# A wait ahead of each gather, on the gather three places earlier, in a two-layer image kernel

## The chip, the cores and the metric

The kernel runs on one core of a Trainium2 chip. The metric is the device time of one execution in microseconds; the median of three timed runs of the kernel before is 800.18 us. Five engines work side by side: TensorE (PE in the profile, with its weight loads shown apart as PEld), VectorE (DVE), ScalarE (ACT), GpSimd (POOL) and SyncE (SP). They meet only through semaphores. Sixteen DMA engines move data between the memory and the engines' own memory (SBUF).

## The reference, cut to what matters

The input is one image of 256 channels and 96x96 points, all float32. Two layers follow one another. The first ends in `x1 = x + value + value * mask`. The second normalises `x1` in groups of channels and then samples the projected image at four learned places ("heads") for each point, each by bilinear interpolation, and adds the four up with softmax weights:

```python
proj = einsum('bchw,oc->bohw', x, Wc) + bc
flows = einsum('bchw,koc->kbohw', x, Woff) + boff      # 4 heads, an offset (x, y) for each point
weights = softmax(einsum('bchw,kc->bkhw', x, Wwt) + bwt, axis=1)
feats = grid_sample_bilinear_zeros(proj, grid + flows)  # 4 neighbours for each head and point
out = x + einsum('kbohw,bkhw->bohw', feats, weights)
```

## The kernel before

Sampling is linear, so the kernel samples the unprojected `x1` and projects afterwards. The first layer and the making of `x1` take the first 300 us. While `x1` is made it is turned to points x channels and stored as `table` in the memory: a row of the table has 512 floats (a point and the one below or above it), and two rows on end, 1024 floats or 4 KB in one piece, are the four neighbours that one point and head needs.

The second layer cuts the 9216 points into 72 tiles of 128 points (`NT = 72`), and these into 36 pairs (`PAIRS`). One **gather** (L1034) is an indirect DMA that GpSimd issues: for one tile and one head it reads, for each of the 128 points, the 4 KB at the row that `index` names, and puts them into `quad[u][k]`, [128, 1024] float32. Rows out of bounds are left out. There are 72 x 4 = 288 gathers, in the order tile by tile, head by head. The buffers are a ring of `DEPTH = 5` tiles (`u = t % 5`), so 20 gathers fit, and GpSimd waits before a gather of tile t until VectorE has used that head's buffer of tile t - 5 (semaphore `added`). At each gather's end its own semaphore `landed[u][k]` is raised by 16; GpSimd issues one gather after another and doesn't wait for any to land.

For each tile TensorE adds up six or seven of the sixteen neighbours into PSUM, by matmuls with diagonal weights that ScalarE writes (`combine`, L1394; `diags`, L1264). Ahead of a head's first matmul it waits for `landed` of that head. VectorE adds the other ten or nine (`add`, L1190), the two tiles of a pair in turns, and the first add of a tile waits until `combine` of that tile has ended (semaphore `combined`). So VectorE has a buffer's last word: the sum of a pair is then turned (`transpose`, L1406), copied by ScalarE (L1277), projected (L1418 and L1420), added to `x1` (L1198) and written out by SyncE (256 KB for each pair, L1006). On TensorE the order is written out: combine(2p), project(p-2), combine(2p+1), two `flows` (the offsets of tiles 20 ahead, L1361), transpose(p-1). VectorE also makes the places and weights of later tiles between its adds (`locate`, `soften`, `weigh`).

GpSimd does nothing else in this part; behind its gathers nothing is queued but the next gathers. SyncE's queue holds only the output writes.

Of the kernel before, what the change touches and what calls it, by code (L numbers as in the profile page):

```python
# [41 lines left out]
HEADS = 4  # L42
# [98 lines left out]
def build(nc, x, WqT, bq, WvT, bv, WpT, bp, out):  # L141
# [7 lines left out]
    with ExitStack() as ctx:  # L149
# [3 lines left out]
        def sem(name):  # L153
            return ctx.enter_context(nc.semaphore(name))
# [19 lines left out]
        def column(name, n=1):  # L174
            if name not in col:
                col[name] = (sum(w for _, w in col.values()), n)
            a, w = col[name]
            return small[:, a:a + w]
# [12 lines left out]
        with ExitStack() as c0:  # L191
# [18 lines left out]
            with ExitStack() as c1:  # L210
# [59 lines left out]
                with nc.Block(no_gpsimd_drain=True) as block:  # L270
                    @block.sync
                    def _(sp):
                        n = HW // PIECES
                        for t in range(CB):
                            for i in range(PIECES):
                                sp.dma_start(xs[:, t, i * n:(i + 1) * n], x_c[t][:, i * n:(i + 1) * n]) \
                                    .then_inc(x_landed[t][i], 16)
                                if t == 0 and i == 0:
                                    sp.dma_start(group[:, :], k_["group"]).then_inc(c_landed, 16)
                                    sp.dma_start(ident[:, :], k_["ident"]).then_inc(c_landed, 16)  # L280
                        sp.dma_start(wv[:, :, :], WvT.rearrange("(t p) n -> p t n", p=P)).then_inc(w_landed, 16)
                        sp.dma_start(column("bvp"), bv).then_inc(w_landed, 16)
                        sp.dma_start(ana[:, :, :], k_["ana"].bitcast(BF16)).then_inc(ana_landed, 16)
                        sp.dma_start(identb[:, :], k_["identb"].bitcast(BF16)).then_inc(bq_landed, 16)
                        sp.dma_start(wq_in, WqT.rearrange("(t p) n -> p t n", p=P)).then_inc(bq_landed, 16)
                        sp.dma_start(wp[:, :, :], WpT.rearrange("(t p) n -> p t n", p=P)).then_inc(bq_landed, 16)
                        sp.dma_start(pick[:, :, :], k_["pick"].bitcast(BF16)).then_inc(bq_landed, 16)
                        for r in range(3):
                            sp.dma_start(bq3[r:r + 1, :], bq.rearrange("(a n) -> a n", a=1)).then_inc(bq_landed, 16)
                        sp.dma_start(column("eye3")[0:3, :], k_["ident"][0:3, 0:3]).then_inc(bq_landed, 16)  # L290
                        sp.wait_ge(bq_landed, 16 * 8)
                        sp.wait_ge(ana_landed, 16)
# [552 lines left out]
            with ExitStack() as c3:  # L845
# [29 lines left out]
                PAIRS = NT // 2  # L875
                DEPTH = 5

                ON_DVE = [[(k, q) for k in range(HEADS) for q in range(n[k])] for n in ((3, 3, 2, 2), (3, 2, 2, 2))]
                ON_PE = [[(k, q) for k in range(HEADS) for q in range(4) if (k, q) not in mine] for mine in ON_DVE]
                ND = [len(mine) for mine in ON_DVE]  # L880
                NP = [len(mine) for mine in ON_PE]
# [72 lines left out]
                landed = [[sem(f"landed{i}_{k}") for k in range(HEADS)] for i in range(DEPTH)]  # L954
# [16 lines left out]
                def added_by(t, n):  # L971

                    return (t // 2) * len(TURNS) + TURNS.index((t % 2, n)) + 1

                def last_of_head(t, k):
                    return max(n for n, (head, _) in enumerate(ON_DVE[t % 2]) if head == k)

                def landings(t):
                    return 16 * (t // DEPTH + 1)
# [5 lines left out]
                with nc.Block(no_gpsimd_drain=True) as block:  # L985
# [24 lines left out]
                    @block.gpsimd  # L1010
                    def _(pool):
                        nc.gpsimd.memset(zeros, 0.0).then_inc(zeros_ready, 1)
                        pool.wait_ge(grid_landed, 32)
                        nc.gpsimd.tensor_scalar(bias_row[:, FLOWS], bias_row[:, FLOWS], W / (W - 1.0), 0.0, ALU.mult, ALU.add) \
                            .then_inc(bias_row_ready, 1)
                        with pool.Fori(0, X_ROUNDS) as j:
                            for u in range(SLOTS):
                                pool.wait_ge(y_ready, j * SLOTS + (u + 1))
                                pool.sem_inc(y_seen, 1)
                                nc.gpsimd.tensor_tensor(x1_ring[u], xs[:, :, ds(j * (SLOTS * CHUNK) + u * CHUNK, CHUNK)],  # L1020
                                                        x1_ring[u], ALU.add).then_inc(x1_ready, 1)

                        for u in range(len(stored)):
                            pool.wait_ge(stored[u], 64 * (NCH // len(stored)))
                        pool.wait_ge(edges_stored, 32)
                        for t in range(NT):
                            u = t % DEPTH
                            if t in FIRST:
                                pool.wait_ge(index_ready, GROUP_OF[t] + 1)
                            for k in range(HEADS):  # L1030
                                if t >= DEPTH:

                                    pool.wait_ge(added, added_by(t - DEPTH, last_of_head(t - DEPTH, k)))
                                nc.gpsimd.indirect_dma_start(quad[u][k], None, table,  # L1034
                                                             bass.IndirectOffsetOnAxis(ap=index[:, t, k:k + 1], axis=0),
                                                             bounds_check=HW + W - 1, oob_is_err=False) \
                                    .then_inc(landed[u][k], 16)

                    @block.vector
                    def _(dve):  # L1040
# [131 lines left out]
                        def add(p, i, n):  # L1172
                            t = 2 * p + i
                            u = t % DEPTH
                            k, q = ON_DVE[i][n]
                            if n == 0:
# [289 lines left out]
```

## Time and profile before

| what | value |
|---|---|
| median of 3 timed runs | 800.18 us (796.23 to 804.17) |
| the profiled execution, its own time | 801.77 us |
| its span in the profile | 800.0 us |
| busy: PE / DVE / POOL / ACT | 632.7 / 575.0 / 394.1 / 351.6 us |
| all DMA traffic | 168.57 MB |
| moved by GpSimd's gathers (queue 0) | 126.06 MB |

The profile is one execution on the chip. Times of rows count from the start of its span. In rows of the timeline the first number is the start in us, the second the duration in us, then come engine, line, operation, the tiles written and read, the number of instructions, and in brackets the engine's idle time before it and what ended that. A line with "DMA" and 40 digits shows the busy share of the 16 DMA engines in 40 equal slices of a window, in tenths. An interval between two gathers is called a pitch below.

### The profile page before, as it was taken

To read this page: it belongs to the slowest core of one execution; us is meant where nothing else is said; L and a number is where in the kernel's file an instruction comes from. 1 tells how busy PE (TensorE), PEld (TensorE's weight loads), DVE (VectorE), ACT (ScalarE), POOL (GpSimd) and SP (SyncE) were. 2 spreads that over 40 slices of the span, in tenths; PEclk is the share of its full clock that TensorE was granted. 3 is DMA by queue.
4 is the path that set the end of the run, shared out by engine and by line. 5 is a ranking of instruction groups with operands and counts; after the bars stand their busy time and mean duration, and the time that the engine had idled before them with its cause. 6 is when DMAs were issued, how large, how long until landed. Compare 5 with 4: busy or idle time off the path is not lost.

```text
span 800.0 us, 11424 instructions
## 1 busy us (share of the span) xinstructions
PE 632.7 (79%) x3216; PEld 507.9 (63%) x3216; DVE 575.0 (72%) x1253; ACT 351.6 (44%) x823; POOL 394.1 (49%) x384
## 2 busy tenths in 40 slices
PE   0399898899867469679887888897889598786695
PEld 0243684777745368568766776685768486575584
DVE  7899894899968864458746775694586656685576
ACT  0188664565617655134424342443244155243330
POOL 0110661244319826566555655665754655755550
PEclk9999999899998965689988988899969889988798
DMA  9700001111118995677789888988977988976651
GB/s 344 305 0 0 1 0 34 40 39 39 30 33 266 341 337 173 176 259 248 259 295 345 283 287 297 352 283 338 336 271 253 370 258 316 313 239 225 219 170 53
DMA packets 76809, 168.57 MB, mean 211 GB/s; under 512 B 14254, under 2 KB 43346, under 8 KB 76638
## 3 DMA queue, kind: packets, MB, share of 16 engines
q0 software_dynamic: 43488, 126.06, 46.8%
q1 hardware_dynamic: 33278, 41.99, 15.0%
q8 instruction: 20, 0.33, 0.2%
q14 instruction: 23, 0.19, 0.1%
HBM read 168.01 MB, written 28.51 MB: 246 GB/s over the span
## 4 chain that ended last, share of the span: by engine, by line
PE 28%; DVE 15%; another core or an unknown queue 12%; issue 8%; ACT 4%; SPq 2%; DMA 2%; POOL 0%; DVEq 0%; POOLq 0%; ACTq 0%
PE ps L1394 14%; DVE ps L1190 11%; PE ps L1418 5%; PE ps L1361 3%; PE ps L1420 2%; ACT v L1264 2%; DMA table<-stage 2%; SPq L999 1%; PE ps L1406 1%; SPq L1001 1%; DVE sums L1190 1%; PE ps L1316 1%; DVE mask L1190 0%; ACT stage L1232 0%
## 5 line engine op out<-in xcount | busy, mean ns | idle before, releaser
L1190 DVE SCALAR_TENSOR_TENSOR ps<-v,weights,ps 128x256 f32<-128x256 f32 x451 | 191.3, 482 | 129.5 <-remote 118.1
L1034 POOL DMA_INDIRECT v<-table,index x204 | 201.8, 989 | 152.6 <-DVE ps L1190 82.3
L1394 PE MATMUL ps<-v 128*128 128x256 f32 x642 | 174.6, 417 | 30.5 <-issue 23.1
L1394 PEld LDWEIGHTS ps<-v 128*128 128x128 f32 x642 | 128.5, 208 | 58.3 <-issue 34.4
L1264 ACT ACTIVATE v<-ident,weights 128x128 f32<-128x128 f32 x468 | 140.2, 388 | 17.9 <-remote 16.5
L1418 PE MATMUL ps<-sample,wps 128*128 128x256 f32 x144 | 50.4, 485 | 22.4 <-ACT sample L1277 22.4
L1277 ACT COPY sample<-ps 128x512 f32<-128x512 f32 x18 | 10.5, 584 | 127.7 <-remote 101.7
L1190 DVE SCALAR_TENSOR_TENSOR ps<-x_ring,weights,ps 128x256 f32<-128x256 f32 x84 | 40.5, 482 | 35.1 <-remote 27.2
L1277 ACT COPY mask<-ps 128x512 f32<-128x512 f32 x18 | 10.5, 586 | 118.8 <-PE ps L1406 61.5
L809 PE MATMUL ps<-wq,high 128*128 128x256 f32 x288 | 62.6, 310 | 0.0
L1034 POOL DMA_INDIRECT x_ring<-table,index x42 | 41.5, 989 | 32.0 <-DVE ps L1190 20.6
L1420 PEld LDWEIGHTS ps<-v,bias 128*128 128x128 f32 x288 | 50.5, 219 | 5.9
L429 ACT ACTIVATE a_ring<-xs,small 128x768 f32<-128x768 f32 (+1 forms) x48 | 48.5, 1023 | 12.7 <-POOL t_ring L419 6.4
L755 POOL TENSOR_TENSOR lows<-s_ring,high 128x512 fp32r<-128x512 f32 x18 | 26.6, 1480 | 54.3 <-DVE high L647 54.3
L1418 PEld LDWEIGHTS ps<-sample,wps 128*128 128x128 f32 x144 | 33.7, 252 | 31.0 <-ACT sample L1277 25.9
L1418 PE MATMUL ps<-mask,wps 128*128 128x256 f32 x144 | 42.3, 421 | 13.8 <-issue 9.3
L1034 POOL DMA_INDIRECT stage<-table,index x42 | 41.6, 989 | 19.2 <-issue 10.2
L711 ACT ACTIVATE sq_ring<-ps 128x1024 f32<-128x1024 f32 x36 | 36.6, 1021 | 31.8 <-PE ps L797 31.8
L419 POOL TENSOR_SCALAR t_ring<-a_ring,small 128x768 f32<-128x768 f32 x24 | 24.7, 1030 | 52.4 <-DVEq L361 39.9
L1361 PEld LDWEIGHTS ps<-wps,xs 128*128 128x128 f32 x288 | 45.6, 234 | 6.1 <-issue 3.5
L1420 PE MATMUL ps<-v,bias 128*128 128x128 f32 x288 | 49.4, 300 | 0.0
L809 PEld LDWEIGHTS ps<-wq,high 128*128 128x128 f32 x288 | 46.5, 200 | 0.0
(170 smaller groups left out, 1194.3 us busy)
## 6 DMA issues: line engine op xcount, KB each, us to landing
table<-stage SPq DMA_DIRECT2D x72, 256.0 KB, 3.1
xs<-in_x_dram SPq DMA_DIRECT2D x12, 768.0 KB, 12.8
out_dram<-mask SPq DMA_DIRECT2D x18, 256.0 KB
out_dram<-ob SPq DMA_DIRECT2D x18, 256.0 KB
syn_ring<-const_syn POOLq DMA_DIRECT2D x18, 192.0 KB, 2.7
v<-table,index POOLq DMA_INDIRECT x204
ana<-const_ana SPq DMA_DIRECT2D x1, 2304.0 KB, 20.6
x_ring<-table,index POOLq DMA_INDIRECT x42
```

What stands on the lines that cost most here:

```text
L419: nc.gpsimd.tensor_scalar(t_ring[u][:, :], a_ring[u][:, :], column("less_mn")[:, t:t + 1], column("sc")[:, t:t + 1], ALU.add, ALU.mult).th ...
L429: S.activation(a_ring[u][:, :], xs[:, t, ds(j * (2 * QCH) + u * QCH, QCH)], ACT.Abs, scale=column("rstd")[:, t:t + 1], bias=column("nmr")[ ...
L711: S.activation(sq_ring[cb][:, :, :], ps[:, 2 * cb:2 * cb + 2, :], ACT.Square, scale=1.0 / HW).then_inc(sq_ready, 1)
L755: nc.gpsimd.tensor_tensor(lows[u][:, 0, :], s2_ring[u][0][:, :], high[u][:, 0, :].bitcast(F32), ALU.subtract).then_inc(low_ready[0], 1)
L809: m = T.matmul(o, (high, lows)[f][u][:, kb, i * P:(i + 1) * P], wq[:, w, kb, :], start=False, stop=kb == CB - 1 and (f, w) == PASSES[-1])
L1034: nc.gpsimd.indirect_dma_start(quad[u][k], None, table, bass.IndirectOffsetOnAxis(ap=index[:, t, k:k + 1], axis=0), bounds_check=HW + W - ...
L1190: V.scalar_tensor_tensor(to, quad[u][k][:, q * C:(q + 1) * C], weights[:, t, k, q:q + 1], before, ALU.mult, ALU.add).then_inc(added, 1)
L1264: S.activation(diag[t % DIAGS][n], ident[:, :], ACT.Copy, scale=weights[:, t, k, q:q + 1]) \
L1361: m = T.matmul(ps[:, flow_bank(g), i * NFLOW:(i + 1) * NFLOW], xs[:, kb, t * P:(t + 1) * P], wps[:, kb, C:NPROJ], start=kb == 0, stop=kb = ...
L1394: m = T.matmul(ps[:, PE_SUM[i], 0:C], diag[t % DIAGS][n], quad[u][k][:, q * C:(q + 1) * C], start=n == 0, stop=n == NP[i] - 1)
L1418: T.matmul(o, wps[:, kb, cb * P:(cb + 1) * P], sample[p % 2][:, kb, :], start=kb == 0, stop=False)
L1420: m = T.matmul(o[:, i * P:(i + 1) * P], bias[:, cb * P:(cb + 1) * P], diag_sum[(2 * p + i) % DIAGS], start=False, stop=i == 1)
```

## The change

Ahead of each gather GpSimd now also waits until the gather three places earlier has landed (all 16 steps of its semaphore). The rest is as before, the wait on `added` included.

```diff
                 PAIRS = NT // 2
                 DEPTH = 5
+
+                IN_FLIGHT = 3
...
                             for k in range(HEADS):
+                                ahead = t * HEADS + k - IN_FLIGHT
+                                if ahead >= 0:
+                                    pool.wait_ge(landed[ahead // HEADS % DEPTH][ahead % HEADS], landings(ahead // HEADS))
                                 if t >= DEPTH:
 
                                     pool.wait_ge(added, added_by(t - DEPTH, last_of_head(t - DEPTH, k)))
```

`landings(t)` is the value that `landed` has once tile t's gather is there: `16 * (t // DEPTH + 1)`.

## Rows read from the trace of the kernel before

**Rows 1.** Busy time of the engines in four stretches; last: PE clock, DMA share, GB/s.

```profile
302.70:328.50 25.80, 20.59 (x79) 17.76 (x80) 6.94 (x43) 7.57 (x28) 19.94 (x20) 0.63 0.73 215
328.50:387.00 58.50, 48.46 (x226) 40.75 (x225) 38.42 (x108) 22.19 (x72) 31.65 (x32) 0.85 0.72 235
387.00:732.00 345.00, 286.20 (x1370) 241.55 (x1369) 229.76 (x613) 135.11 (x438) 206.65 (x209) 0.88 0.85 298
732.00:774.00 42.00, 35.79 (x169) 31.01 (x169) 28.81 (x71) 16.21 (x53) 26.68 (x27) 0.85 0.71 207
```

**Rows 2.** Waits from 310 to 780 us: us in total, times, longest.

```profile
DVE ps L1190 <- remote: 145.4, 18, 19.4
...
POOL v L1034 <- DVE ps L1190: 82.3, 52, 5.6
```

**Rows 3.** Timeline of GpSimd, one round of sixteen gathers in the middle stretch.

```profile
493.10 0.99 POOL L1034 DMA_INDIRECT x_ring<-table,index  x1 [4.47 <-DVE ps L1190]
495.45 0.99 POOL L1034 DMA_INDIRECT stage<-table,index  x1 [1.36 <-DVE ps L1190]
...
499.87 0.99 POOL L1034 DMA_INDIRECT v<-table,index  x1 [0.30 <-issue]
...
514.12 0.99 POOL L1034 DMA_INDIRECT v<-table,index  x1 [0.30 <-issue]
519.58 0.98 POOL L1034 DMA_INDIRECT v<-table,index  x1 [4.47 <-DVE ps L1190]
```

**Rows 4.** Timeline around that round's end: tile 29 on TensorE, pair 14 on VectorE.

```profile
506.25 2.75 PE L1394 MATMUL ps<-stage,v 128*128 128x256 f32 x12
...
517.13 0.49 DVE L1190 SCALAR_TENSOR_TENSOR ps<-x_ring,weights,ps 128x256 f32<-128x256 f32 x1 [6.84 <-remote]
...
518.31 0.48 DVE L1190 SCALAR_TENSOR_TENSOR ps<-v,weights,ps 128x256 f32<-128x256 f32 x1
```

**Rows 5.** Timeline at four other places: gathers with few others under way, an output write.

```profile
413.57 0.98 POOL L1034 DMA_INDIRECT v<-table,index  x1 [4.54 <-DVE ps L1190]
639.93 0.99 POOL L1034 DMA_INDIRECT v<-table,index  x1 [0.58 <-DVE ps L1190]
...
641.32 0.37 SPq L1006 DMA_DIRECT2D out_dram<-ob  x1
...
643.78 0.99 POOL L1034 DMA_INDIRECT v<-table,index  x1 [2.87 <-issue]
...
757.13 0.98 POOL L1034 DMA_INDIRECT x_ring<-table,index  x1 [4.42 <-DVE ps L1190]
...
772.95 0.99 POOL L1034 DMA_INDIRECT v<-table,index  x1 [0.30 <-issue]
```

**Rows 6.** DMA in slices of 0.25 us: windows from 411, 636, 757 and 770 us.

```profile
DMA  9989764210000000095688952099488998498755
...
DMA  9999989889999984996778977895237988995496
...
DMA  0000000786642000894552299486779697798756
...
DMA  8648943499487798887994424130000000000000
```

**Rows 7.** The last store of the table, GB/s (slices of 0.2 us from 295), first gather.

```profile
297.57 0.74 SPq L1001 DMA_DIRECT2D table<-stage  x1
...
GB/s 323 328 358 364 313 307 364 333 323 415 348 312 307 307 348 338 328 333 307 369 359 353 358 251 62 26 20 26 26 20 26 10 0 0 0 0 0 0 0 0
...
302.70 1.11 POOL L1034 DMA_INDIRECT v<-table,index  x1 [17.42 <-issue]
```

**Rows 8.** DMA queues from 387 to 732 us: packets, MB, share of 16 engines.

```profile
q0 software_dynamic: 29952, 95.57, 79.1%
q1 hardware_dynamic: 7072, 6.82, 5.6%
```

**Rows 9.** Timeline at the end: the last pair's adds on VectorE.

```profile
783.26 6.75 DVE L1190 SCALAR_TENSOR_TENSOR ps<-v,weights,ps 128x256 f32<-128x256 f32 x17
```

## The prediction

> **What bounds the kernel now.** I read the busy table by stretches first, because the change touches only the gathers. They are issued from 302.7 to 773 us in four stretches of 20, 32, 209 and 27 [rows 1]. In the long middle stretch 209 gathers take 345 us, one in 1.65 us. A pair of tiles is 8 gathers, so 345 us are 26.1 pairs; each costs 286.2 / 26.1 = 11.0 us of matmul time, 8.8 us of VectorE and 5.2 us of ScalarE, out of 13.2 us. No engine is full there, and the DMA engines are 85% busy. So something goes round in a circle, and the next view is GpSimd's timeline. It shows the circle: a round of sixteen gathers from 493.10 to the next round's 519.58, 26.5 us [rows 3]. The first four come slowly, the rest at the engine's own pitch, (514.12 - 499.87) / 11 = 1.295 us. Then GpSimd stands still: its ring of 20 buffers is full, and it waits for VectorE to use a buffer five tiles back; such waits sum to 82 us for one family of the buffers alone [rows 2].
>
> Why is VectorE late? The waits put 145 us of its idle time, in 18 pieces, on a "remote" releaser that the profile can't name [rows 2]. One piece can be seen: tile 29's last matmuls end at 506.25 + 2.75 = 509.0, but VectorE's first add of that tile starts at 517.13 [rows 4]. TensorE's signal was held for 8 us, and came 3.0 us after the round's last gather was issued at 514.12 [rows 3]. The trace doesn't say what holds it. What it says is the shape: a burst of gathers 1.295 us apart, signals held until the burst is over, then a pause of 5.46 us between gathers (514.12 to 519.58), then the next burst.
>
> **What the change removes, adds and moves.** It removes nothing and moves nothing; it adds one wait ahead of 285 gathers. Behind GpSimd's wait only later gathers are queued; TensorE waits for their landing, VectorE for TensorE. With the wait, three gathers go round: a gather may start when the one three ahead has landed and GpSimd has woken, so the mean pitch is (time from issue to landing + waking) / 3, or 1.295 us if that is more.
>
> Waking: VectorE's fifth add of pair 14 (the third for tile 28's head 0, which frees that buffer) starts at 518.31, lasts 0.48 and so ends at 518.79 [rows 4]; the gather that waited for it starts at 519.58 [rows 3]. That is 0.79 us.
>
> Landing has no row of its own, so I bound it by when a gather's packets stop. The gather issued at 413.57 [rows 5] is alone; its packets run from 415.25 to 417.25 [rows 6], so the last goes 3.7 us after issue. What follows the last packet I take from the table's last store: its packets stop at 301.4 and the first gather starts at 302.70; less 0.79 for waking, the landing was seen at 301.9, 0.5 us after the packets [rows 7]. So alone: 4.2 us. The other end is a gather with others and an output write beside it: issued at 639.93, with a write at 641.32, and the next gather only at 643.78 [rows 5]. The DMA share dips at 643.0 and stays high until about 645.1, before the next gather's packets can come [rows 6]: 5.2 + 0.5 = 5.7 us. Where many rows of the table are out of bounds, at the image's two ends, gathers are smaller: the one of 757.13 sends until 760.25 [rows 5, 6], so 3.1 + 0.5 = 3.6 us alone; the very last, of 772.95, with two others ahead of it, until about 777.0, so 4.0 + 0.5 = 4.5 us.
>
> Which value? There is one output write for every 8 gathers, and 3 are under way when it comes. I take 5 gathers of 8 at the lower end and 3 at the upper: (5 x 4.2 + 3 x 5.7) / 8 = 4.76 us in the middle, (5 x 3.6 + 3 x 4.5) / 8 = 3.94 us at the ends. The pitches are (4.76 + 0.79) / 3 = 1.85 us, and (3.94 + 0.79) / 3 = 1.58 us.
>
> Does it bite where the old wait didn't? Twelve of a round's sixteen gathers are issued 1.295 us apart; three such steps are 3.9 us, less than 4.2 + 0.79. So nearly every one of these is held. The DMA engines are not the limit: 79.1% of 345 us for 209 gathers is 1.31 us each, 5.6% for 26 output writes 0.74 us each [rows 8], together 1.31 + 0.74 / 8 = 1.40 us for each gather. Nor are the consumers: 8 x 1.85 = 14.8 us a pair stands against 11.0 us of matmuls. The wait on the ring goes idle: with 3 under way, 17 buffers of 20 are landed, 31 us of work in hand, and so the 5.46 us pauses go. That is the change's gain, and it is already in the sum, since I price every gather at the new pitch. An already satisfied wait I take at nothing: the 0.30 us between gathers in the burst hold such a wait on the ring today [rows 3].
>
> The sum: 209 x 1.85 = 387 us for the middle (345 today), 79 x 1.58 = 125 us for both ends (126 today). The last gather is then issued at 302.7 + 512 - 1.6 = 813 us, against 772.95. After it come its landing, 4.5 us, four matmuls of tile 71's last head, 4 x 2.75 / 12 = 0.9 us [rows 4], and what follows from the last pair's second add: today that starts 6.75 / 17 = 0.4 us after 783.26 [rows 9] and the end is 800.0, so 16.35 us. 813 + 4.5 + 0.9 + 16.35 = 835 us. The span is 800.0 us, its execution took 801.77, the median 800.18; so I take span and median as one and forecast **835 us**.
>
> With all gathers alone the same sum has pitches of 1.66 and 1.46 us: 302.7 + 347 + 116 - 1.5 + 3.6 + 0.9 + 16.35 = 785 us. With all at the upper end, pitches of 2.16 and 1.76: 302.7 + 452 + 139 - 1.8 + 4.5 + 0.9 + 16.35 = 914 us.
>
> **A page's rule beside it.** The gather alone needs 3.7 us to its last packet [rows 6]. The Trainium skill, "DMA: Bandwidth & Descriptors", Anatomy of one DMA, fits such a DMA as 2.0 us plus its bytes over 436 GB/s; for the middle's 0.46 MB that is, as an estimate, 3.1 us to landing, which the trace here contradicts. By it the pitch would be 1.3 us, and the wait would hold nearly nothing (third rival).
>
> **Rivals.** First, *slower still*: the held signals stay. If TensorE's signals are held as long as gathers follow one another at all, the ring fills as today and a round is fifteen steps of 1.85 us and the 5.46 us pause, 33.2 us, or 2.08 for a gather; 209 x (2.08 - 1.85) = 47 us more, 882 us. For it: the signal came only after the burst [rows 3, 4]. Against it: GpSimd would now stand idle 1.85 - 0.99 = 0.86 us after every gather, where the burst has 0.30 us [rows 3], so a burst in that sense no longer exists.
>
> Second, *faster*: the three gathers don't disturb one another. The place is the DMA engines in the middle stretch; with pauses gone and each landing in 4.2 us, the pitch is 1.66, the burst's waste is gone, and the ends gain: 785 us. It decides at a mean landing of about 4.4 us in the middle: then the pitch is 1.73, the sum 785 + 209 x 0.07 = 800 us. For it: a steady stream leaves the DMA engines 1.40 of 1.85 us busy. Against it: an output write falls among every eight gathers, and the gather of 639.93 paid for that with 1.5 us. The Trainium skill, same page, Latency and other measured facts, says that a lighter load on the memory makes a DMA's fixed part smaller; no row here shows that apart from queueing.
>
> Third, *no change*: landings come before GpSimd asks, the wait is empty, 800 us. It needs landings under 3 x 1.295 - 0.79 = 3.1 us; the packets alone last until 3.7 us after issue in the middle and 3.1 us at the ends, so only a few gathers can be so.
>
> **How the numbers follow.** A run of this kernel tells 1% from nothing, 8 us. The forecast with its own range, 810 to 860, gets 0.58; held signals (882) 0.18; no disturbance (785) 0.10; the empty wait 0.06; sums between 792 and 808 for other landings 0.08. Slower by over 1%: 0.58 + 0.18 = 0.76; within 1%: 0.06 + 0.08 = 0.14; faster: 0.10. The range leaves out the faster rival and the upper part of the held one: 796 to 884 us.
>
> **What would show it.** Right: gathers in the middle about 1.85 us apart without the 5 us pauses; their idle time ended by a landing and no longer by VectorE's adds; DMA share in the middle near 1.40 / 1.85 = 76%; VectorE's "remote" waits replaced by waits on TensorE, and TensorE's on landings; the last gather near 813 us and about 22 us from it to the end. Wrong: pauses of 5 us that remain (first rival), a pitch of 1.66 (second), or 1.295 in bursts (third). The weakest number is the landing with three under way: 0.1 us of it moves the time by 0.1 / 3 x 288 = 9.6 us.

## The result and the profile after

The changed kernel takes 883.27 us (median of ten runs, 879.36 to 887.20) against 803.60 us for the kernel before beside it: a ratio of 1.100, 95% interval 1.097 to 1.104. The forecast was 835 us with a range to 884. The sign was right, the size was not: 10% slower instead of 4%. The profiled execution has a span of 879.7 us. All lines of the code behind the new wait stand five further down (L1039 is the gather, L1195 VectorE's add, L1399 `combine`).

The busy table by stretches, for the 52 gathers ahead of the middle, the 209 of the middle and the 26 steps behind it, answers to [rows 1]; the two rows below it are the DMA queues of the middle stretch and answer to [rows 8].

```profile
301.50:394.60 93.10, 78.02 (x345) 61.95 (x345) 53.65 (x171) 33.84 (x114) 51.80 (x52) 0.85 0.71 206
394.60:811.50 416.90, 314.72 (x1360) 238.99 (x1360) 232.38 (x616) 137.29 (x445) 207.31 (x210) 0.89 0.79 247
811.50:856.10 44.60, 36.36 (x144) 27.86 (x143) 26.37 (x67) 11.34 (x36) 25.76 (x26) 0.85 0.66 188
```

```profile
q0 software_dynamic: 30134, 96.06, 74.2%
q1 hardware_dynamic: 7072, 6.82, 4.8%
```

The time is lost where the gathers are: the middle takes 416.9 us for 209 of them, 1.995 us each, against 345 us [rows 1]. No engine became full: the busy time of VectorE and GpSimd is that of before, TensorE's granted clock too (0.89 against 0.88), and the DMA engines are less busy than before.

The waits from 310 to 860 us (total, times, longest) answer to [rows 2].

```profile
DVE ps L1195 <- PE ps L1399: 237.6, 50, 8.0
...
PEld ps L1399 <- DMA v<-table,index: 122.0, 100, 3.7
PE ps L1399 <- DMA v<-table,index: 83.1, 90, 3.3
POOL v L1039 <- DVE ps L1195: 73.5, 80, 3.2
POOL v L1039 <- DMA v<-table,index: 62.3, 47, 3.2
```

VectorE's "remote" row is gone. It waits for TensorE now, and TensorE for gathers. GpSimd has no wait over 3.2 us left, where it had 5.6. The row that still puts 73.5 us of GpSimd's idle time down to VectorE is not the ring's wait: in the trace the add that a gather needs had always ended at least 12.8 us before the gather started. VectorE only happened to raise the same semaphore for a later buffer just then, and most of these waits end with a landing too. In the chain of work that ended last (shares of the span, by what released each step), gathers from the table make up about a third:

```profile
DMA 34%; DVE 15%; PE 12%; issue 7%; SPq 3%; POOL 2%; ACT 1%; POOLq 0%; ACTq 0%; DVEq 0%
```

GpSimd's timeline in the middle answers to [rows 3]: no burst and no long pause, an irregular pitch.

```profile
610.72 0.99 POOL L1039 DMA_INDIRECT v<-table,index  x1 [2.17 <-DMA stage<-table,index]
612.16 0.99 POOL L1039 DMA_INDIRECT v<-table,index  x1 [0.45 <-issue]
613.91 0.99 POOL L1039 DMA_INDIRECT v<-table,index  x1 [0.75 <-DMA stage<-table,index]
615.72 0.99 POOL L1039 DMA_INDIRECT v<-table,index  x1 [0.82 <-DVE ps L1195]
618.08 0.99 POOL L1039 DMA_INDIRECT v<-table,index  x1 [1.37 <-DVE ps L1195]
```

From the timeline of TensorE and VectorE at the same place, to set beside [rows 4]: the last matmuls of a tile and VectorE's first add of it.

```profile
613.17 1.13 PE L1399 MATMUL ps<-stage,v 128*128 128x256 f32 x4 [0.61 <-DMA stage<-table,index]
614.34 0.49 DVE L1195 SCALAR_TENSOR_TENSOR ps<-x_ring,weights,ps 128x256 f32<-128x256 f32 x1 [6.75 <-PE ps L1399]
```

The matmuls end at 613.17 + 1.13 = 614.30 and the add starts at 614.34. So 0.04 us lie between them, where before the signal was held for 8 us. Last, the timeline of the end, from the last gather on:

```profile
856.10 0.99 POOL L1039 DMA_INDIRECT v<-table,index  x1 [0.31 <-issue]
...
860.92 0.73 PEld L1399 LDWEIGHTS ps<-v 128*128 128x128 f32 x4 [0.26 <-DMA v<-table,index]
...
862.09 6.36 DVE L1195 SCALAR_TENSOR_TENSOR ps<-v,weights,ps 128x256 f32<-128x256 f32 x16 [5.00 <-PE ps L1399]
```

### The profile page after: what moved, and what is told of

The parts are those of the page before. It is cut to its first block, busy times and chain, and to the rows that moved or that the text cites. A ratio compares the mean times of both kernels' runs of the same rounds, so it can differ in the third digit from the quotient of the medians.

```text
span 879.7 us, 11687 instructions
## 1 busy us (share of the span) xinstructions
PE 668.4 (76%) x3216; PEld 503.9 (57%) x3216; DVE 576.4 (66%) x1253; ACT 351.8 (40%) x823; POOL 395.2 (45%) x384
## 4 chain that ended last, share of the span: by engine, by line
DMA 34%; DVE 15%; PE 12%; issue 7%; SPq 3%; POOL 2%; ACT 1%; POOLq 0%; ACTq 0%; DVEq 0%
DMA v<-table,index 22%; DVE ps L1195 14%; PE ps L1399 8%; DMA x_ring<-table,index 5%; DMA stage<-table,index 5%; PE ps L1423 3%; SPq L1001 2%; DMA table<-stage 2%; SPq L1003 2%; PE ps L1425 1%; POOL v L1039 1%; PE ps L1321 0%; POOL stage L1039 0%; DVE mask L1195 0%; ACT stage L1237 0%
## 5 line engine op out<-in xcount | busy, mean ns | idle before, releaser
L1195 DVE SCALAR_TENSOR_TENSOR ps<-v,weights,ps 128x256 f32<-128x256 f32 x451 | 191.9, 483 | 195.6 <-PE ps L1399 195.4
L1039 POOL DMA_INDIRECT v<-table,index x204 | 202.5, 993 | 209.1 <-DVE ps L1195 73.5
L1399 PE MATMUL ps<-v 128*128 128x256 f32 x642 | 196.8, 436 | 83.7 <-DMA v<-table,index 83.1
L1399 PEld LDWEIGHTS ps<-v 128*128 128x128 f32 x642 | 121.4, 210 | 138.5 <-DMA v<-table,index 122.3
L1195 DVE SCALAR_TENSOR_TENSOR ps<-x_ring,weights,ps 128x256 f32<-128x256 f32 x84 | 40.6, 483 | 47.2 <-PE ps L1399 47.2
L1399 PE MATMUL ps<-stage,v 128*128 128x256 f32 x154 | 48.0, 442 | 23.7 <-DMA stage<-table,index 23.7
L1399 PE MATMUL ps<-x_ring,v 128*128 128x256 f32 x140 | 47.8, 472 | 18.1 <-DMA x_ring<-table,index 17.7
L1039 POOL DMA_INDIRECT stage<-table,index x42 | 41.7, 993 | 41.9 <-DMA x_ring<-table,index 18.4
L1039 POOL DMA_INDIRECT x_ring<-table,index x42 | 41.7, 992 | 36.1 <-DVE ps L1195 14.2
L429 ACT ACTIVATE a_ring<-xs,small 128x768 f32<-128x768 f32 (+1 forms) x48 | 48.6, 1023 | 12.8 <-POOL t_ring L419 6.4
L1399 PEld LDWEIGHTS ps<-stage,v 128*128 128x128 f32 x154 | 29.6, 209 | 39.6 <-DMA stage<-table,index 36.3
L711 ACT ACTIVATE sq_ring<-ps 128x1024 f32<-128x1024 f32 x36 | 36.6, 1022 | 31.7 <-PE ps L797 31.7
L1423 PE MATMUL ps<-sample,wps 128*128 128x256 f32 x144 | 47.0, 459 | 0.7 <-ACT sample L1282 0.7
L1425 PE MATMUL ps<-v,bias 128*128 128x128 f32 x288 | 47.5, 291 | 0.0
```

The lines of the kernel that those rows point to most:

```text
L429: S.activation(a_ring[u][:, :], xs[:, t, ds(j * (2 * QCH) + u * QCH, QCH)], ACT.Abs, scale=column("rstd")[:, t:t + 1], bias=column("nmr")[ ...
L711: S.activation(sq_ring[cb][:, :, :], ps[:, 2 * cb:2 * cb + 2, :], ACT.Square, scale=1.0 / HW).then_inc(sq_ready, 1)
L1039: nc.gpsimd.indirect_dma_start(quad[u][k], None, table, bass.IndirectOffsetOnAxis(ap=index[:, t, k:k + 1], axis=0), bounds_check=HW + W - ...
L1195: V.scalar_tensor_tensor(to, quad[u][k][:, q * C:(q + 1) * C], weights[:, t, k, q:q + 1], before, ALU.mult, ALU.add).then_inc(added, 1)
L1399: m = T.matmul(ps[:, PE_SUM[i], 0:C], diag[t % DIAGS][n], quad[u][k][:, q * C:(q + 1) * C], start=n == 0, stop=n == NP[i] - 1)
L1423: T.matmul(o, wps[:, kb, cb * P:(cb + 1) * P], sample[p % 2][:, kb, :], start=kb == 0, stop=False)
```

## The experiments

In each kernel the middle stretch is the same 209 gathers, so its length over 209 is the mean pitch (for the kernel before, the row of [rows 1] ends 1 us short of it). The **landing** (from a gather's issue to the last step of its semaphore) is printed by no view while several are under way; where it stands below I took it from the trace's semaphore events, as a mean over those 209. The trace doesn't hold all 16 steps of every landing: in the mean 16.0 with one under way, 15.5 with two, 14.6 with three, but 11.1 with four, 11.7 in the fastest kernel below, and only 6.8 in the kernel before. The landings of the rows with four and more, and of the kernel before, are thus those of the last step on record and may be somewhat short. Landing over pitch is the mean number under way.

| kernel | middle, us | pitch | landing | under way | time, us | ratio to before, same chip |
|---|---|---|---|---|---|---|
| before | 345 | 1.65 | 5.68 | 3.4 | 803.6 | |
| at most 1 | 1065.6 | 5.10 | 4.29 | 0.84 | 1768.1 (one run) | |
| at most 2 | 553.8 | 2.65 | 4.48 | 1.7 | 1073.3 (one run) | |
| **at most 3, the change** | 416.9 | 1.995 | 5.10 | 2.6 | 883.3 | 1.100 |
| at most 4 | 348.2 | 1.67 | 5.59 | 3.4 | 797.4 | 0.988 (0.980 to 0.996) |
| at most 6 | 356.4 | 1.71 | 5.61 | 3.3 | 811.6 | 1.010 (1.007 to 1.013) |
| 3, nearly no output writes | 405.5 | 1.94 | 4.96 | 2.6 | 870.1 (one run) | |
| 3, spaced by at least 1.56 | 419.1 | 2.005 | 5.09 | 2.5 | 886.7 | 1.104 (1.099 to 1.108) |
| no cap, spaced by 1.82 | 382.7 | 1.83 | 5.22 | 2.85 | 850.3 | 1.056 (1.051 to 1.061) |
| no cap, spaced by 1.49 | 314.7 | 1.51 | 5.72 | 3.8 | **757.9** | **0.943** (0.939 to 0.947) |
| 4, spaced by at least 1.49 | 348.1 | 1.67 | 5.53 | 3.3 | 792.7 | 0.984 (0.979 to 0.989) |

### The cap alone: one, two, four, six

The edit, shown for one:

```diff
-                IN_FLIGHT = 3
+                IN_FLIGHT = 1
```

One under way. 

> One gather under way instead of three. Theory (round trip: pitch = (time from issue to landing + 0.79 us of waking) divided by the number under way; landing grows with the number under way): a gather alone lands in about 4.2 us in the middle and 3.6 us at the ends, so the pitches are 4.98 and 4.4 us and the time is about 302 + 209 x 4.98 + 79 x 4.4 + 20 = 1710 us. Rival (a gather needs the 5.1 us of the changed kernel even alone, so the others under way cost nothing): 5.9 and 5.3 us, 1970 us.

Two. 

> Two gathers under way. Theory: landing between that of one and that of three, 4.6 us in the middle and 4.0 us at the ends, pitches 2.7 and 2.4 us, about 302 + 564 + 190 + 22 = 1080 us. Rival (landing 5.1 us whatever is under way): pitches 2.94 and 2.65 us, 1150 us.

Four. 

> Four gathers under way. Theory: landing grows to about 5.6 us in the middle and 4.8 us at the ends, pitches 1.60 and 1.40 us, both under the 1.65 us of the kernel before, and TensorE's signals stay on time as with three: about 302 + 334 + 111 + 23 = 770 us, faster than before. Rival (held signals come back as soon as gathers follow each other at less than about 1.6 us): rounds of 16 gathers with a 5 us pause return, at or above the 800 us of before.

Six. 

> Six gathers under way. Theory of the round trip alone: the limit is above what is ever under way today (four to five), so it hardly bites: the DMA engines' 1.40 us a gather would allow 302 + 403 + 24 = 730 us if signals stay on time. Rival (held signals come with bursts at 1.295 us, which six allow): like the kernel before, 795 to 805 us, with its pauses of 5 us.

With one under way the landing has a row: the page's list of DMA issues, whose last number is the median from issue to landing.

```profile
v<-table,index POOLq DMA_INDIRECT x204, 4.2
...
x_ring<-table,index POOLq DMA_INDIRECT x42, 4.3
```

GpSimd's timeline of the same run gives the other half of the term: 5.16 and 5.20 us between gathers, less 4.3, leaves about 0.9 us for the waking. The semaphore events have it directly: the next gather starts 0.78 us (median) after the last step.

```profile
700.49 0.99 POOL L1039 DMA_INDIRECT v<-table,index  x1 [4.13 <-DMA stage<-table,index]
705.65 0.99 POOL L1039 DMA_INDIRECT v<-table,index  x1 [4.17 <-DVE ps L1195]
710.85 0.99 POOL L1039 DMA_INDIRECT v<-table,index  x1 [4.21 <-DVE sums L1195]
```

So a lone gather lands in 4.2 to 4.3 us, and waking after it takes 0.78 us. The formula pitch = (landing + waking) / cap then gives 5.07, 2.63 and 1.96 us for one, two and three; the stretches show 5.10, 2.65 and 1.995. What is not constant is the landing: 4.29, 4.48, 5.10, and 5.59 us with four. The formula is a lower bound, met where every gather is held by the cap. The trace shows 281 of 287 gathers started 0.78 to 0.84 us after the landing that they wait for with one under way, 276 of 286 with two, 228 of 285 with three, but 102 of 284 with four and 2 of 282 with six. So four gains only 1%, where I had expected 770 us from it, though its landing is the 5.6 us that I had expected: the formula gives 1.59 us, the pitch in the middle is 1.67, that of before, and part of the held signals is back. With six the cap hardly ever binds, and they are back nearly in full. VectorE's waits, from 310 to 860 us, with four and then with six:

```profile
DVE ps L1195 <- PE ps L1399: 114.0, 29, 8.7
...
DVE ps L1195 <- remote: 28.9, 4, 15.3
```

```profile
DVE ps L1195 <- remote: 114.8, 15, 19.4
```

### What makes a landing long: writes, bytes, bunches

Cap of three; the output writes carry one partition of 128:

```diff
-sp.dma_start(out_c[:, :, ...], ob[p % 2][:, :, :])
+sp.dma_start(out_c[0:1, :, ...], ob[p % 2][0:1, :, :])
```

> Three gathers under way as in the changed kernel, but each pair's output write carries one of 128 partitions (2 KB in place of 256 KB), so nearly all of the output is left out. In the changed kernel the 209 middle gathers land 5.10 us after issue in the mean and come 1.995 us apart. Theory: gathers disturb one another; the output writes account only for the smaller part of the growth from 4.29 us (one under way) to 5.10. Then the landing is about 4.8 us, the middle pitch about 1.86 us, and the time about 883 - 209 x 0.13 = 855 us. Rival, the step of the prediction: a gather without a write beside it lands as if it were alone, 4.2 to 4.3 us; then the pitch is about 1.69 us and the time about 883 - 209 x 0.30 = 820 us.

The busy table's row for the middle:

```profile
396.20:801.70 405.50, 322.34 (x1360) 246.53 (x1360) 230.81 (x612) 135.71 (x440) 206.65 (x210) 0.85 0.77 238
```

The middle takes 405.5 us against 416.9: leaving nearly all writes out was worth 11 us of it, 0.055 us of pitch and 0.14 us of landing. On this run's chip the kernel before took 815.8 us, 1.5% more than the 803.6 beside the changed kernel; with 1.5% taken off the 405.5 the writes would be worth some 17 us, so the size is only roughly known. The landing stays at 4.96 us, 0.7 above a lone gather (0.6 with the 1.5% off). The rival, which was my prediction's own step, is refuted, and the theory's 1.86 us was still too low a pitch. The changed kernel's own trace says the same without a second chip: 115 of the 209 gathers have no packet of an output write between issue and landing, and these land in 4.83 us in the mean, not in 4.2; the other 94 land in 5.42 us.

Cap of three, half of each gather left out:

```diff
-nc.gpsimd.indirect_dma_start(quad[u][k], None, table,
+nc.gpsimd.indirect_dma_start(quad[u][k][:, 0:QUAD // 2], None, table,
```

> Three under way, but each gather reads only the first half of each row pair, 512 of 1024 floats (2 KB for a point); the other half of each buffer is old data, so the samples are wrong by that half and all the consumers' work stays. Theory: the packets' time on the DMA engines is what a landing is made of beyond a fixed part; a gather alone sends for 2.0 us of its 4.2, so half of it saves about 1.0 us alone, and half of the 0.8 us that three under way add: landing 5.10 - 1.0 - 0.4 = 3.7 us, middle pitch (3.7 + 0.78) / 3 = 1.49 us, time near 883 - 288 x 0.45 = 755 us, unless TensorE's 11.0 us a pair (1.38 a gather) or a held signal binds first. Rival: the landing is a cost for each of the 128 pieces whatever their length: landing stays above 4.8 us, pitch above 1.85, time above 850 us.

It took 782.3 us, and the landing fell to 3.47 us (by the steps on record, 6.7 of 16 in the mean): 1.6 us less for half of the bytes, with 2.2 under way in the mean (2.6 in the change, which by the table above is worth some 0.3 us of it at most). A cost for each piece whatever its length is refuted; the bytes count. The time fell by less than the landing, and the reason stands in the busy row of the middle and in VectorE's waits:

```profile
386.10:710.90 324.80, 281.10 (x1368) 230.68 (x1368) 228.76 (x608) 133.58 (x432) 208.33 (x210) 0.93 0.60 170
```

```profile
DVE ps L1195 <- remote: 86.1, 13, 19.8
```

The signals are held again, with at most three under way and the DMA engines only 60% busy. So neither the number under way nor the DMA load is what holds them; in this run the cap ends the wait of some 50 gathers of 285 by the steps on record, and many follow at 1.3 us again.

Cap of three with fills on GpSimd ahead of the wait, to spread the irregular pitch of the timeline above (`zeros` is a tile that nobody reads any more):

```diff
+                                if t * HEADS + k > 0:
+                                    pool.wait_ge(paced, 3 * (t * HEADS + k))
+                                for i in range(3):
+                                    nc.gpsimd.memset(zeros[:, i * 85:(i + 1) * 85], 0.0).then_inc(paced, 1)
                                 ahead = t * HEADS + k - IN_FLIGHT
```

> The changed kernel (three under way), and ahead of each landing wait GpSimd also makes three fills of 96 x 85 floats of a tile that nobody reads any more, about 0.19 us each: gathers can't come closer than about 1.17 + 0.56 = 1.73 us, where the changed kernel has many 1.3 us apart and as many over 2.2 us. Theory: part of the 5.10 us to landing with three under way is this uneven order, since a gather close behind another lands late; evenly spaced the landing falls to about 4.8 us, the middle pitch from 1.995 to (4.8 + 0.78) / 3 = 1.86 us, and the time by 209 x 0.13 = 28 us to about 855 us, although GpSimd has more work. Rival: spacing doesn't matter, the landing is 5.1 us with three under way whatever their order; then pitches under 1.73 us are only cut off, the mean pitch is 2.0 us or more, the time 883 us or up to 900.

My theory fell. The three fills (each a `memset`, which writes zeros) run in 0.40 us, not 0.56, so the least pitch was 1.56 us and not 1.73; but the gathers 1.3 us apart were gone, and the landing was 5.09 us as without the fills, the time 886.7 us. The opposite test takes the cap away and keeps an even pitch near that of the change, with an addition of 96 x 256 floats ahead of each gather:

```diff
+                                if t * HEADS + k > 0:
+                                    pool.wait_ge(paced, t * HEADS + k)
+                                nc.gpsimd.tensor_tensor(zeros, zeros, zeros, ALU.add).then_inc(paced, 1)
```

> The kernel before, without a wait on landings, with a 96 x 256 addition on GpSimd ahead of each gather, some 0.7 to 1.0 us: gathers evenly 1.87 to 2.2 us apart, about the mean pitch of the changed kernel (1.995 us) without its wait. Theory: the landing depends on how many gathers are under way at a time, whatever holds them apart; at an even 2.0 us it is 5.0 us (5.10 in the changed kernel), and the time is the pitch's: 302 + 287 x 2.0 + 24 = 900 us (863 at 1.87). Rival: the wait makes bunches and these the long landings: evenly spaced the landing is about 4.5 us, near that of two under way, at the same pitch.

GpSimd's timeline shows a steady 1.82 us:

```profile
499.34 1.01 POOL L1038 DMA_INDIRECT v<-table,index  x1 [0.16 <-DVE ps L1194]
500.38 0.61 POOL L1034 TENSOR_TENSOR zeros<-zeros 96x256 f32<-96x256 f32 x1
501.16 1.01 POOL L1038 DMA_INDIRECT v<-table,index  x1 [0.16 <-DVE ps L1194]
```

Evenly spaced, with 2.85 under way and without any wait on landings, the landing is 5.22 us. So bunches don't make it long: it goes with the number under way in the rows of the table, whatever holds the gathers apart.

### Spacing in place of the cap

The kernel before, with one fill of 96 x n floats ahead of each gather, n = 8, 128, 185, 256, and then two of 128 and three of 85:

```diff
+                                if t * HEADS + k > 0:
+                                    pool.wait_ge(paced, t * HEADS + k)
+                                nc.gpsimd.memset(zeros[:, 0:n], 0.0).then_inc(paced, 1)
```

n = 8. 

> The kernel before, without the wait on landings; ahead of each gather GpSimd fills 96 x 8 floats of a tile that nobody reads any more, about 0.1 us and its own step, so that gathers can't come closer than about 1.45 us (1.295 before). Theory: TensorE's signals are held while gathers follow one another at GpSimd's own pitch, with 0.30 us between them; already a small gap lets signals through now and then: the 'remote' idle time of VectorE falls from 145 us to below 50, and the time falls to about 780 us. Rival: the signals are held by the number of gathers under way or by the DMA engines' load, which this hardly changes: 'remote' stays above 100 us, and the time stays at 795 to 810 us.

n = 128. 

> As the run before it, with a fill of 96 x 128 floats, about 0.2 us: gathers at least about 1.55 us apart, so some four under way. Theory: no held signals (VectorE's 'remote' below 20 us), no 5 us pauses, a steady pitch near 1.6 us against 1.66 in the kernel before: last gather at 302.7 + 287 x 1.6 = 762 us, end near 785 us, 2% faster than before. Rival: signals stay held as long as gathers follow one another at all: pauses stay, a round of sixteen takes 15 x 1.55 + 5.5 = 28.8 us, 1.80 us for a gather, time about 830 us.

n = 185. 

> The kernel before, without a wait on landings, with a fill of 96 x 185 floats ahead of each gather: gathers at least about 1.43 us apart, between the fills that gave 1.38 (797 us, 'remote' of VectorE 104 us) and 1.49 (758 us, no 'remote'). Theory: signals are held below some pitch between these two; if 1.43 is above it, the time is 302 + 287 x 1.45 + 25 = 743 us, unless TensorE, with 1.38 us of matmuls for each gather, is then the bound (755 us). Rival: it is below it: 'remote' pauses come back in part, 775 to 795 us.

n = 256. 

> The kernel before, with one fill of 96 x 256 floats (about 0.31 us) ahead of each gather and no wait on landings: gathers at least 1.17 + 0.31 = 1.48 us apart (1.38 in the run with the 128-wide fill, which was 2% faster than the kernel before, with 'remote' at 104 us). Theory: TensorE's signals are held only while gathers follow one another at nearly GpSimd's own pitch; 'remote' of VectorE falls below 40 us, the mean pitch is 1.55, the time 302 + 287 x 1.55 + 25 = 772 us by the first chip, 785 by the second. Rival, held at any steady pitch: 'remote' stays about 100 us, rounds of 15 x 1.48 + 5.5 us, pitch 1.73, 825 us.

2 x 128. 

> As the run before it, with two fills of 96 x 128 floats (about 0.22 us each): gathers at least 1.17 + 0.44 = 1.61 us apart. Theory: 'remote' of VectorE near none, no 5 us pauses, a steady pitch of 1.63 us, time 302 + 287 x 1.63 + 25 = 795 us, about the kernel before. Rival, held at any steady pitch: 15 x 1.61 + 5.5 us a round, pitch 1.85, 860 us.

3 x 85. 

> The even spacing of the first run of this set without its wait on landings: three fills of 96 x 85 floats, at least 1.73 us apart. Theory: landings near 4.9 us, no held signals, pitch 1.74 us, time 302 + 287 x 1.74 + 25 = 826 us: 57 us under the changed kernel with as few gathers under way (4.9 / 1.74 = 2.8), so the changed kernel's cost is the wait for the landing with its waking, not the small number under way. Rival, held at any steady pitch: pauses stay, pitch 1.95, 885 us.

The least pitch is the one in GpSimd's timeline in a steady stretch; fills partly hide in the gap between two gathers, so it came out lower than expected in all but two of these. With n = 8 the gap took up nearly the whole fill, the pitch moved by 0.01 us and the time by 1%, where I had expected 780 us. The runs with 8 and 128 are from the chip on which the kernel before takes 815.8 us; the ratios allow for that.

| fill | least pitch, us | VectorE's "remote", us | time, us | ratio to before, same chip |
|---|---|---|---|---|
| none | 1.295 | 145.4 | 803.6 | |
| 8 | 1.305 | 142.2 | 820.8 | 1.008 (1.004 to 1.012) |
| 128 | 1.38 | 104.3 | 797.5 | 0.978 (0.972 to 0.985) |
| 185 | 1.43 | 77.8 | 780.2 | 0.970 (0.964 to 0.976) |
| 256 | 1.49 | no row | 757.9 | 0.943 (0.939 to 0.947) |
| 2 x 128 | 1.52 | no row | 767.7 | 0.955 (0.951 to 0.959) |
| 3 x 85 | 1.56 | no row | 777.9 | 0.968 (0.964 to 0.973) |

The same row of the waits with 8, 128 and 185:

```profile
DVE ps L1194 <- remote: 142.2, 15, 19.9
```

```profile
DVE ps L1194 <- remote: 104.3, 14, 14.3
```

```profile
DVE ps L1194 <- remote: 77.8, 18, 10.6
```

And with 256, where no "remote" row of any engine is left: the waits, the middle stretch, its gather queue, and GpSimd's timeline.

```profile
DVE ps L1195 <- PE ps L1399: 110.0, 35, 6.6
```

```profile
379.20:693.90 314.70, 271.09 (x1362) 218.00 (x1360) 231.63 (x614) 135.83 (x440) 277.29 (x419) 0.97 0.94 329
```

```profile
q0 software_dynamic: 30225, 96.39, 87.3%
```

```profile
607.47 1.00 POOL L1039 DMA_INDIRECT v<-table,index  x1 [0.16 <-issue]
608.47 0.33 POOL L1035 MEMSET zeros<- 96x256 f32 x1
608.96 1.00 POOL L1039 DMA_INDIRECT v<-table,index  x1 [0.17 <-DVE ps L1195]
...
610.45 1.00 POOL L1039 DMA_INDIRECT v<-table,index  x1 [0.16 <-DVE ps L1195]
...
613.39 1.00 POOL L1039 DMA_INDIRECT v<-table,index  x1 [1.61 <-DVE ps L1195]
```

Held signals fade as the least pitch grows from 1.295 to 1.43 and are gone at 1.49; beyond that each step of the pitch only costs time. The rival "held at any steady pitch" is refuted. At 1.49 the gathers run evenly through the whole middle but for two late ones (the last row above is one of them), GpSimd never waits for its ring, and the kernel beats both the one before and the changed one: 757.9 us, 5.7% below before. The last experiment puts a cap of four on this kernel:

> At most four under way, and ahead of each landing wait the fill of 96 x 256 floats that alone spaced gathers evenly by 1.49 us and gave 758 us, with some 3.8 under way in the mean. Theory: the cap has a price of its own, (landing + waking) / 4: with 5.6 us to landing (5.6 + 0.78) / 4 = 1.6 us, so about 302 + 287 x 1.6 + 24 = 785 us, 3 to 4% over the fill alone; what helps is the spacing, and the wait on landings only costs. Rival: evenly spaced gathers seldom have a fourth one ahead that isn't there yet, the wait binds on few, and the time is that of the fill alone, 758 to 765 us.

```profile
383.40:731.50 348.10, 289.14 (x1363) 223.57 (x1361) 231.04 (x614) 135.75 (x440) 276.23 (x418) 0.94 0.89 296
```

348.1 us against 314.7 for the same 209 gathers, and 792.7 us (expected 785; the rival 758 to 765). With the signals already free, the wait on landings is pure cost. (The formula's lower bound is 1.58 us here, the pitch 1.67, with 71 of 284 gathers held.)

## Why the forecast had the sign and missed the size

Set against the profiled execution, by the prediction's own terms:

| term | forecast | measured |
|---|---|---|
| first gather | 302.7 | 301.5 |
| middle, 209 gathers | 387 (1.85 each) | 416.9 (1.995 each) |
| both ends, 78 steps | 123.4 | 93.1 + 44.6 = 137.7 |
| last gather to the end | 22 | 879.7 - 856.1 = 23.6 |
| span | 835 | 879.7 |

**The mechanism was right.** Three gathers go round. In the trace's events 228 of the 285 gathers with the new wait start 0.78 to 0.84 us after the third one ahead has landed, which is the 0.79 taken for waking. The long pauses go, the ring's wait goes idle (its add is never less than 12.8 us old), and TensorE's 314.7 us of matmuls in 416.9 us show that no consumer took over.

**The step that failed is the landing with three under way**: "I take 5 gathers of 8 at the lower end and 3 at the upper", 4.76 us in the middle and 3.94 at the ends. Both of its ends were well read: the lone gather's 4.2 us is the measured 4.2 to 4.3, and the gather of 639.93, taken at 5.7, has its last step on record after 5.5 us. The mixture was wrong. It let a gather without an output write beside it land as if it were alone, where the run nearly without writes shows 4.96 us with three under way, and the change itself 4.83 us for the gathers that meet no write. Other gathers lengthen a landing most, a write adds to it. The middle landed in 5.10 us, which makes (5.10 + 0.79) / 3 = 1.96 us of pitch; the gathers that the cap didn't hold came later than their landing allowed, which makes it 1.995. Together that is 30 us more than forecast, some 23 of them by the landing. At the ends the landings were 4.5 and 4.4 us, that is, the upper end (4.5) throughout instead of three times in eight: 14 us more. These two terms, less 1.2 us at the start and plus 1.6 us at the end, are the whole difference of 44.7 us.

The row that misled me is the gather of 639.93 [rows 5]. I read its 1.5 us over a lone gather as the price of the write of 641.32. But two gathers were under way too when it was issued, and the second, of 638.36, until about 643.3:

```profile
636.01 0.99 POOL L1034 DMA_INDIRECT v<-table,index  x1 [0.93 <-DVE ps L1190]
638.36 0.99 POOL L1034 DMA_INDIRECT v<-table,index  x1 [1.36 <-issue]
```

A bound read where two causes act together may be kept as a bound, but not handed to one of them as its price.

**The first rival** gave 882 us, and the measurement is 883, but its mechanism didn't happen, and that the range to 884 holds the measurement is luck, since its upper end came from this rival. The rival needs held signals and 5.46 us pauses, and the signals come 0.04 us after the matmuls with no wait over 3.2 us on GpSimd. The objection to it, that a burst with gaps is no burst, was right: the runs with fills show the signals free from a pitch of 1.49 us on. **The second rival** needed a mean landing of 4.4 us; that is what two under way have, not three. **The third** needed landings under 3.1 us; only the halved gathers came near that. The Trainium skill, "DMA: Bandwidth & Descriptors", Anatomy of one DMA, gives 2.0 us plus bytes over 436 GB/s, 3.1 us as an estimate for these gathers; the run with one under way shows 4.2 to 4.3, so the trace still disagrees. The Trainium skill, same page, Latency and other measured facts, ties a smaller fixed part to a lighter load; the direction fits the 5.72 to 4.29 us of the table, though no run here shows how much of that is queueing.

**The DMA share** was forecast at 76% for a pitch of 1.85; it is 79% at 1.995. A gather took more DMA time than before: 74.2% x 416.9 / 209 = 1.48 us, not the 1.31 of [rows 8], which I had held fixed.

**Where the gain went.** There was one. Free signals and no pauses are worth 345 - 314.7 = 30 us in the middle alone, as the evenly spaced kernel shows. The cap of three takes 416.9 - 314.7 = 102 us in the same stretch. After a landing its place stands empty for the 0.8 us of waking, so a cap of three keeps only 2.6 under way, and the even pitch of 1.49 us needs 3.8.

**What stays open:** what holds TensorE's signals while gathers follow one another closely, and why it fades between 1.30 and 1.49 us. The runs exclude the number under way and the DMA load, and that GpSimd is busy at all: in the best kernel it is busy 277 of 314.7 us in the middle. They don't name the mechanism. One rival is untested: the kernels with the most held signals are those whose traces miss most of the landings' steps (6.4 to 7.0 of 16 on record, 11 and more in the others), and no run shows whether the recording has a part in the hold.

## What to carry to other kernels

A cap on transfers under way sets a least pitch: (landing + waking) / cap. The landing must be that of the number under way, so measure it at that number, or price it at the upper bound; between a lone transfer and a full queue it grew here from 4.3 to 5.7 us. And if a burst is what hurts, space it: a pause before each issue has no round trip in it, where a wait for completion pays the whole round trip and its waking.

## What the runs showed of the hardware that was not expected

- TensorE's signals are held while GpSimd issues gathers at its own pitch: 145 us of VectorE's waiting at 1.295 us, 104 at 1.38, 78 at 1.43, none at 1.49. More work on GpSimd made the kernel 5.7% faster.
- Gathers with fewer others under way take more of the DMA engines' time for the same bytes: 31.7% x 1065.6 / 209 = 1.62 us with one under way and 1.48 with three, against 1.31 in the kernel before and 87.3% x 314.7 / 209 = 1.31 at an even 1.49 us. The row of the run with one under way:

```profile
q0 software_dynamic: 30096, 95.90, 31.7%
```

- One gather in the middle, the 208th of the program, is late in every kernel here: the one of 643.78 before [rows 5], and that of 613.39 in the best kernel, 2.94 us behind its predecessor in an otherwise even 1.49. Neither the cap nor a full output write causes it, since it is as late without them. In the best kernel the 114th is as late, at 471.63 us; in the kernel before that one came on time, 1.31 us behind its predecessor. What delays them is open.
